# A graph-attention kernel: its first layer as h times W and then attention for every pair, and w_heads times a_heads on VectorE

**Trace summary.** How to read it: one execution, slowest core, us unless ns; L and a number is a source line. 1 busy time by engine, 2 the same in 40 slices (tenths; PEclk the granted TensorE clock), 3 DMA queues, 4 the chain that set the end, 5 groups by cost and what they waited for, 6 DMA issues and landing times.

```text
span 135.5 us, 2540 instructions; the slowest of 8 cores (134.1 to 135.5 us)
## 1 busy us (share of the span) xinstructions
PE 128.0 (94%) x810; PEld 100.8 (74%) x810; DVE 89.6 (66%) x245; ACT 86.9 (64%) x220; POOL 84.3 (62%) x116
## 2 busy tenths in 40 slices
PE   4999999999999999999999999999999799997990
PEld 1354774534797998799999899998997578885750
DVE  1203507987744599995376794887838989759880
ACT  3227849989899979994684676559635767241310
POOL 2300600276369789899779947999998778412810
PEclk9999999999999999999999999999999999999999
DMA  4899998000000000000000000000000001000122
GB/s 97 250 238 357 316 259 290 19 0 5 0 0 5 0 2 0 0 5 0 0 0 0 7 0 0 0 2 5 0 0 0 5 0 77 0 0 0 77 83 79
DMA packets 3005, 7.38 MB, mean 54 GB/s; under 512 B 432, under 2 KB 816, under 8 KB 2864
## 3 DMA queue, kind: packets, MB, share of 16 engines
q1 hardware_dynamic: 2992, 7.22, 17.9%
HBM read 6.17 MB, written 1.05 MB: 53 GB/s over the span
## 4 chain that ended last, share of the span: by engine, by line
PE 85%; POOL 8%; DVE 2%; issue 2%; ACT 1%; POOLq 0%; ACTq 0%
PE ps L1175 72%; PE ps L1158 6%; PE ps L1312 3%; POOL late L486 2%; POOL lend L465 2%; PE ps L1270 2%; PE ps L1436 1%; POOL late L481 1%; POOL h_lo L458 1%; POOL wo L514 1%; PE ps L1344 1%; DVE wo L776 1%; PE ps L1395 1%; DVE late L843 1%; POOL c_rs L435 0%
## 5 line engine op out<-in xcount | busy, mean ns | idle before, releaser
L458 POOL TENSOR_TENSOR h_lo<-lend,h_hi 128x512 fp32r<-128x512 f32 x12 | 15.6, 1301 | 0.8 <-ACT h_hi L1006 0.8
L1175 PE MATMUL ps<-lend,ht_full 128*128 128x512 f32 x32 | 15.0, 601 | 0.0
L1175 PE MATMUL ps<-wo_hi,h_hi 128*128 128x256 f32 x48 | 14.1, 293 | 0.0
L1175 PE MATMUL ps<-wo_hi,h_lo 128*128 128x256 f32 x48 | 13.4, 279 | 0.0
L1175 PE MATMUL ps<-wo_lo,h_hi 128*128 128x256 f32 x48 | 13.4, 279 | 0.0
L432 POOL TENSOR_SCALAR a_ve<-a_mv 128x2 f32<-128x2 f32 x4 | 0.8, 191 | 20.1 <-DVE a_mv L616 20.0
L465 POOL TENSOR_SCALAR lend<-lend 128x512 f32<-128x512 f32 x16 | 10.5, 655 | 3.7 <-ACT lend L951 3.5
L974 ACT ACTIVATE lend<-lend,zm 128x128 f32<-128x128 f32 x32 | 12.4, 401 | 0.0
L1158 PE MATMUL ps<-ident_bf 128*128 128x512 bf16 x30 | 10.2, 466 | 1.9 <-POOL ident_bf L412 1.9
L502 POOL TENSOR_TENSOR lend<-lend,zr 128x512 f32<-128x512 f32 x8 | 8.5, 1061 | 5.0 <-DVE zr L697 4.9
L951 ACT ACTIVATE lend<-ps 128x512 f32<-128x512 f32 x16 | 9.6, 598 | 2.5 <-PE ps L1175 2.3
(11 more groups left out here) (193 smaller groups left out, 396.9 us busy)
## 6 DMA issues: line engine op xcount, KB each, us to landing
lend<-in_all SPq DMA_DIRECT2D x4, 512.0 KB, 7.1
xa<-in_all SPq DMA_DIRECT2D x4, 256.0 KB, 9.1
wo<-in_all SPq DMA_DIRECT2D x1, 1024.0 KB, 12.3
rows_bc<-in_all SPq DMA_DIRECT2D x1, 768.0 KB, 13.7
out<-res SPq DMA_DIRECT2D x3, 256.0 KB, 2.0
l1w_sb<-in_all SPq DMA_DIRECT2D x1, 512.0 KB, 15.6
ffn_sb<-in_all SPq DMA_DIRECT2D x1, 512.0 KB, 16.3
out<-res SPq DMA_DIRECT2D x2, 128.0 KB, 2.7
```

The lines of the kernel that those rows point to most:

```text
L458: pool.tensor_tensor(h2_lo[:, u, :, :].rearrange("p c n -> p (c n)"), h2v[u % 2][:, :], h2_hi[:, u, :, :].rearrange("p c n -> p (c n)").bi ...
L1175: return pe.matmul(out_, lhs, rhs, start=start, stop=stop)
```

**Old kernel.**

- device time, median of 3: 137.5 us (137.18 to 137.6)
- profiled execution, its own time and span: 137.28 us, span 135.5 us
- TensorE matmul busy: 128.0 us, 94%, granted clock 1.00 throughout
- VectorE, ScalarE, GpSimd busy: 89.6, 86.9, 84.3 us
- chain that ended last: TensorE 85%, GpSimd 8%, VectorE 2%
- 20 to 40 us: TensorE, VectorE, ScalarE, GpSimd busy: 20.00, 15.09, 18.92, 8.32 us
- 40 to 100 us: the same: 59.70, 42.59, 44.22, 52.58 us
- 100 to 136 us: the same: 30.19, 27.24, 14.17, 18.69 us
- TensorE idle that another engine ended, whole span: 1.9 us for the identity at the start, and 0.8, 0.6 and 0.5 us late

**Task.**

```python
h = relu(layernorm(x))                          # x: 64 graphs of 128 nodes x 256
Wh = einsum('bnf,hfo->bhno', h, W_heads)        # 4 heads, each 256 x 256
f1 = einsum('bhno,ho->bhn', Wh, a[:, :O]); f2 = einsum('bhno,ho->bhn', Wh, a[:, O:])
e = leaky(f1[..., :, None] + f2[..., None, :])  # masked by adj
heads = elu(einsum('bhnm,bhmo->bhno', softmax(e), Wh))    # concatenated: 128 x 1024
out = elu(the same attention with W_out (1024 x 256), a_out)
y = relu(out @ w1 + b1) @ w2 + b2 + out
x = x + layernorm(y) * gamma + beta
h = relu(layernorm(x)); mi, mj = h @ Wi.T, h @ Wj.T
x = x + deg * (mi + b) + adj @ mj
```

**Modification.** W times a is no longer a matmul. The 16 rows of a arrive as rows, VectorE splits them into three bf16 parts, TensorE spreads each row over all partitions (`spread`, 16 bf16 matmuls), and VectorE takes 16 dot products with W (`head_scores`), then splits the result. The transposed copy of W and its two loads are gone. Pairs 1, 2 and 3 split the transposed h (`ht_high`, `ht_low`) and take h times W in three fp32r matmuls, pair 0 in f32; all pairs then do attention in `h2_early`, with a copy of the product out of PSUM by ScalarE and VectorE. The units `gh_unit` and `h2_unit` and the splits of attention and of attention times h are gone. Pair 0 now also splits its ELU output and does the product with W_out in three matmuls. All four lists, the order of the loads and all bank tables are new. The diff, cut to its core:

```diff
-FULL = 2
-FULL_OUT = 1
+FULL = 1
+FULL_OUT = 0
...
-            load_x(pair(0)); load_cols(); load_heads(0); load_heads(1); load_heads_t(); load_x(pair(1)); load_adj(); load_x(pair(2)); load_out()
-            load_rows(); load_l1w(); load_ffn_weights(); load_x(pair(3)); store(pair(0)); store(pair(1)); store(pair(2)); store_half(pair(3), 0)
+            load_x(pair(0)); load_a_rows(); load_heads(0); load_heads(1); load_x(pair(1)); load_adj(); load_x(pair(2)); load_out(); load_x(pair(3))
+            load_cols(); load_rows(); load_l1w(); load_ffn_weights(); store(pair(0)); store(pair(1)); store(pair(2)); store_half(pair(3), 0)
...
+            rstd1(pair(0)); rstd1(pair(1)); rstd1(pair(2)); rstd1(pair(3)); soft(pair(0), 0); out_low(0); soft(pair(0), 1); out_low(1)
+            soft(pair(1), 0); elu_less(pair(0), 0); soft(pair(1), 1); elu_less(pair(0), 1); h2_low(pair(0), 0); out_low(2); elu_less(pair(0), 2)
+            out_low(3); h2_low(pair(0), 1); elu_less(pair(0), 3); h2_low(pair(0), 2); soft(pair(2), 0); elu_less(pair(1), 0); h2_low(pair(0), 3)
...
-            def wa_copy():
-
-                dve.wait_ge(wa_done, H)
-                dve.tensor_copy(wa[:, :, :, :].rearrange("p c j h -> p (c j h)"), ps[:, WA_BANK, 0:COLS]).then_inc(wa_ready, 1)
-
+            def a_rows_split():
+
+                dve.wait_ge(a_rows_landed, 16)
+                dve.wait_ge(a_zeroed, 1)
+                dve.tensor_copy(a_parts[0:COLS, :], a_rows).then_inc(a_split, 1)
+                dve.wait_ge(a_split, 1)
+                dve.tensor_tensor(a_rest, a_rows, a_parts[0:COLS, :], ALU.subtract).then_inc(a_split, 1)
+                dve.wait_ge(a_split, 2)
+                dve.tensor_copy(a_low, a_rest).then_inc(a_split, 1)
+                dve.tensor_copy(a_parts[STEP:STEP + COLS, :], a_rest).then_inc(a_split, 1)
+                dve.wait_ge(a_split, 3)
+                dve.tensor_tensor(a_parts[2 * STEP:2 * STEP + COLS, :], a_rest, a_low, ALU.subtract).then_inc(a_split, 1)
+
+            def head_scores(hd):
+
+                dve.wait_ge(a_spread, hd + 1)
+                dve.wait_ge(heads_in[hd // 2], 16)
+                for c in range(C):
+                    for j in range(2):
+                        last = dve.tensor_tensor_reduce(head_products[:, hd, c, j, :], ps[:, A_BANK[hd], j * F:(j + 1) * F], wh[:, c, hd, :], 1.0, 0.0,
+                                                        ALU.mult, ALU.add, wa[:, c, j, hd:hd + 1])
+                last.then_inc(wa_ready, 1)
+
+            def wa_split():
+
+                dve.wait_ge(wa_ready, H)
+                dve.tensor_copy(wa_hi[:, :, :, :].rearrange("p c j h -> p (c j h)"), wa[:, :, :, :].rearrange("p c j h -> p (c j h)")).then_inc(wa_ready, 1)
+                dve.wait_ge(wa_ready, H + 1)
+                dve.tensor_tensor(wa_lo[:, :, :, :].rearrange("p c j h -> p (c j h)"), wa[:, :, :, :].rearrange("p c j h -> p (c j h)"),
+                                  wa_hi[:, :, :, :].rearrange("p c j h -> p (c j h)").bitcast(F32), ALU.subtract).then_inc(wa_ready, 1)
 
...
+            def ht_low(p):
+
+                wait(dve, "ht_hi", p)
+                dve.tensor_tensor(ht_lo[p.k][:, :, :], ps[:, HT_BANK[p.k][0], :].rearrange("p (c n) -> p c n", c=C), ht_hi[p.k][:, :, :].bitcast(F32),
+                                  ALU.subtract).then_inc(S["ht_lo"], 1)
...
+            selectors(); norm1_stats(pair(0)); norm1_var(pair(0)); a_rows_split(); head_scores(0); head_scores(1); norm1_stats(pair(1))
+            norm1_stats(pair(2)); norm1_var(pair(1)); norm1_var(pair(2)); head_scores(2); head_scores(3); heads_low(0); ht_low(pair(1)); adj_cast()
+            heads_low(1); f_rows_split(pair(0)); mask_cast(); norm1_stats(pair(3)); wa_split(); norm1_var(pair(3)); wv_odd(pair(0), 1)
...
+            def ht_high(p):
+
+                wait(act, "ht_done", p)
+                act.activation(ht_hi[p.k][:, :, :], ps[:, HT_BANK[p.k][0], :].rearrange("p (c n) -> p c n", c=C), ACT.Copy).then_inc(S["ht_hi"], 1)
...
+            row_selectors(); norm1(pair(0)); ht_copy(pair(0)); wv_even(pair(0), 0); heads_high(0); heads_high(1); norm1(pair(1)); norm1(pair(2))
+            ht_high(pair(1)); out_high(0); ht_high(pair(2)); out_high(1); out_high(2); wv_even(pair(0), 2); wv_even(pair(1), 0); out_high(3)
+            l1w_high(); ffn_high(); score_leaky(pair(0), 0); score_leaky(pair(0), 1); norm1(pair(3)); soft_exp(pair(0), 0); soft_exp(pair(0), 1)
...
-            def heads_products(hd, bank_free=()):
+            def spread(hd, bank_free=()):
 
                 freed(bank_free)
 
                 if hd == 0:
-                    pe.wait_ge(cols_landed, 16)
-                pe.wait_ge(heads_t_in[hd // 2], 16)
-                for c in range(C):
-                    for k in range(C):
-                        last = mm(ps[:, WA_BANK, 0:COLS].rearrange("p (c j h) -> p c j h", c=C, j=2)[:, c, :, hd],
-                                  wh_t[:, hd, k, c * P:(c + 1) * P], a_cols[:, hd, :, k], k == 0, k == C - 1)
-                last.then_inc(wa_done, 1)
+                    pe.wait_ge(rowsel_ready, 1)
+                    pe.wait_ge(a_split, 5)
+                for r in range(4):
+                    last = pe.matmul(ps[:, A_BANK[hd], r * P:(r + 1) * P], rowsel[:, 4 * hd + r, :], a_parts[:, :], start=True, stop=True)
+                last.then_inc(a_spread, 1)
 
 
...
-            def gh_unit(p, u, bank_free=()):
-
-                freed(bank_free)
-
-                b, c = u // 2, u % 2
-                if u == 0:
-                    wait(pe, "h_lo", p)
-                wait(pe, "at_lo", p, b + 1)
-                cols = slice(c * P, (c + 1) * P)
-                three(ps[:, GH_BANK[p.k][u], :], (h_hi[p.e][:, b, cols], h_lo[p.e][:, b, cols]),
-                      (at_hi[p.e][:, b, :], at_lo[p.e][:, b, :]), True, True).then_inc(S["gh_done"], 1)
-
-
             def wv_unit(p, u, bank_free=()):
 
                 freed(bank_free)
 
                 b, half = u // 2, u % 2
-                if p.is_first() and u < 2:
-                    pe.wait_ge(heads_in[half], 16)
-                wait(pe, "ht_copied", p)
                 rows, heads = slice(b * P, (b + 1) * P), slice(half * 2, half * 2 + 2)
-                for c in range(C):
-                    last = mm(ps[:, GH_BANK[p.k][u], :].rearrange("p (h o) -> p h o", h=2), ht_full[p.k][:, c, rows], wh[:, c, heads, :], c == 0, c == C - 1)
-                last.then_inc(S["gh_done"], 1)
+                out_ = ps[:, WV_BANK[p.k][u], :].rearrange("p (h o) -> p h o", h=2)
+                if p.k < FULL:
+                    if p.is_first():
+                        pe.wait_ge(heads_in[half], 16)
+                    wait(pe, "ht_copied", p)
+                    for c in range(C):
+                        last = mm(out_, ht_full[p.k][:, c, rows], wh[:, c, heads, :], c == 0, c == C - 1)
+                else:
+                    if p.k == FULL:
+                        pe.wait_ge(wh_lo_ready, half + 1)
+                    wait(pe, "ht_lo", p)
+                    for c in range(C):
+                        last = three(out_, (ht_hi[p.k][:, c, rows], ht_lo[p.k][:, c, rows]), (wh_hi[:, c, heads, :], wh_lo[:, c, heads, :]), c == 0, c == C - 1)
+                last.then_inc(S["wv_done"], 1)
 
 
             def h2_early(p, u, b, bank_free=()):
...
 
                 wait(pe, "wv_even" if u < 2 else "wv_odd", p, b + 1)
-                wait(pe, "at_hi", p, b + 1)
+                wait(pe, "at_copied", p, b + 1)
                 probs = slice(u * P, (u + 1) * P)
                 for oc in range(C):
                     cols = slice(oc * P, (oc + 1) * P)
-                    last = mm(ps[:, H2_BANK[p.k][u], oc * 2 * P + b * P:oc * 2 * P + (b + 1) * P], wv[p.k][:, b, u, cols],
-                              at_full[p.k][:, b, probs], True, True)
+                    last = mm(ps[:, H2_BANK[p.k][u], oc * 2 * P + b * P:oc * 2 * P + (b + 1) * P], wv[p.e][:, b, u, cols],
+                              at[p.e][:, b, probs], True, True)
                 if b == 1:
...
-            def h2_unit(p, u, oc, bank_free=()):
-
-                freed(bank_free)
-
-                if u == oc == 0:
-                    wait(pe, "gh_lo", p)
-                    if p.k == FULL:
-                        pe.wait_ge(wh_lo_ready, 2)
-                cols = slice(oc * P, (oc + 1) * P)
-                for c in range(C):
-                    last = three(ps[:, H2_BANK[p.k][u], oc * 2 * P:(oc + 1) * 2 * P],
-                                 (wh_hi[:, c, u, cols], wh_lo[:, c, u, cols]),
-                                 (gh_hi[:, c, u, :, :].rearrange("p b n -> p (b n)"),
-                                  gh_lo[:, c, u, :, :].rearrange("p b n -> p (b n)")), c == 0, c == C - 1)
-                if oc == C - 1:
                     last.then_inc(S["heads_done"], 1)
 
...
-                if p.is_first():
-                    pe.wait_ge(wa_ready, 1)
-                wait(pe, "ht_copied", p)
```

(123 more changed lines are left out.)

253 lines of the change are left out of this document (76 added, 177 removed).

**Forecast.** TensorE was taken to bound the kernel until about 100 us; its step changes summed to about 4 us less, perhaps 5, with half a microsecond taken off, giving 133.5 us, between 131.3 and 136.8 us.

**Outcome.** Change in run time: -2.8%.

The changed kernel takes 133.54 us (133.22 to 133.89), the kernel before 137.45 us on the same chip: ratio 0.972, 95% interval 0.969 to 0.975. Its profiled execution has a span of 131.8 us on the slowest core; before it was 135.5 us. Two of the six executions of the last kernel of this study, the changed one with one swap, had two cores of one die at a granted clock of 0.83 and took 146.4 us; such executions are left out of every ratio, and its other four took 132.05 to 132.6 us.

What follows compares the result with a forecast made beforehand.

Steps and rivals of the forecast that it cites:

- the 5 us that it held possible: Whole kernel: about 5 us less instead of 4 if the small attention matmuls pack without their group's gaps.
- Main cause: W times a on TensorE: 32 passes of 3.7 us become 16 bf16 passes, probably near 1 us, minus 2.5 us.
- The first layer: TensorE, h times W and attention: pairs 2 and 3 1.6 us more each, pair 1's h times W 1.7 us less.
- Pair 0's product with W_out: On TensorE: from 7.8 us to 48 matmuls of 0.12 us, minus 2.0 us.
- The score rows: TensorE, three pairs: six short matmuls instead of four long passes give another 0.8 us.
- The tail: Behind 100 us: hangs on the last pair and stays as it is.
- GpSimd and the start: VectorE's chain before the first scores and GpSimd's extra splits, 2.6 us on a busy engine: half a microsecond taken off.
- The other side: VectorE's chain makes wa some 3 us later, GpSimd stalls TensorE mid-kernel by 2.6 us: 139 us; slower given 0.14.

Runs made afterwards that it cites:

- the last kernel of this study: The changed kernel with pair 1's layernorm variance put ahead of pair 2's statistics in VectorE's list: 132.55 us, ratio 0.962 to the kernel before.

**Why the time was right and some of its terms were not.**

The forecast was 133.5 us and the kernel takes 133.54 us, ratio 0.972 (0.969 to 0.975). The direction and the reason hold: TensorE is busy nearly all of the time, and the time follows the length of its list. That the number fits so well is luck: terms missed in both directions. The forecast's own terms add to 3.8 us less and half a microsecond more, which is 134.2 us; 133.5 us leans towards the 5 us that it held possible if the small attention matmuls pack well.

- **Main cause.** W times a left TensorE. Moved alone into the kernel before, it gives 134.08 us against 137.99 us, ratio 0.971 (0.965 to 0.977): as much as the whole change. The forecast gave it 2.5 of some 4 us. The 32 passes step 3.41 us on TensorE and the 16 spreading matmuls 0.95 us, so 2.5 us was right for the passes. The whole list gets 3.15 us shorter: two warm-up matmuls fewer, in whose place the spreading stands, and less marked idle time give 1.2 us on top, and other products step 0.4 us more.
- **The first layer.** The step "1.6 us more for each of pairs 2 and 3, 1.7 us less for pair 1", 1.5 us more in all, failed: the list's share for the first layer falls from 38.99 to 38.01 us. The 128-column attention passes were priced at 0.136 us, the group's busy time over its count (8.7 us for 64). They step 0.115 us in the kernel before (7.37 us for 64) and 0.108 us in the changed one (13.82 us for 128). That group's busy time held overlap with its neighbours, which the forecast took for the step, though it named the possibility.
- **Pair 0's product with W_out.** Forecast 2.0 us less. With this product alone put back to f32 the kernel takes 0.8%, 1.1 us, more (ratio to before 0.980 in place of 0.972), and the product's own steps are 0.65 us of that. The 32 f32 passes were priced at 7.8 us of busy time and step 0.217 us each, 7.0 us; and the fp32r matmuls that replace them were priced at 0.12 us and step 0.128 us on the mean of all pairs (24.61 us for 192), as they step more where another kind of matmul stands ahead of them.
- **The score rows.** Forecast 0.8 us less, measured 0.67 us.
- **What the forecast left out.** The groups that the change leaves as they are step 44.94 us in place of 46.31 us, with the same matmuls; the largest part is in transposes (6.03 to 5.26 us). With W times a moved alone they stay at 46.33 us, and with all but W times a changed they fall to 44.87 us, so the rest of the change brings it. I take it for gaps that the new orders took away; which order or bank does it wasn't tried.
- **The tail.** Forecast to stay as it is. From the last product with W_out to the last result it takes 30.77 us in place of 30.45 us, and the last store landed 0.4 us later behind that result (2.78 against 2.36 us, mean of eight cores; 2.35 us in the changed kernel with pair 1's variance taken ahead of pair 2's load, so this part comes and goes). So of 4.9 us that the kernel is ahead at the last product with W_out, the mean span keeps 4.1 us.
- **GpSimd and the start.** Half a microsecond was taken off for GpSimd's four more splits and VectorE's chain at the start. GpSimd costs nothing that shows: with pair 0's W_out product in f32, which also drops the four splits, the kernel is 1.1 us slower, about as much as TensorE's list is longer, 1.2 us. VectorE's dot products show no cost by themselves either: no marked wait of TensorE is for them, and the first score rows come at 16.65 us in place of 20.32 us, mean of eight cores. What VectorE did cost was an order nobody priced: pair 1's variance behind pair 2's load. TensorE waits there on the seven cores on which that load is late. The swap of the two alone gives ratio 0.962 in place of 0.972, so this stall hid 1.0% of the gain.
- **The other side.** The forecast's way to a slower kernel was a late W times a and a fuller GpSimd, 139 us. Neither came. A kernel of that time did come up, for another reason: W times a moved alone with pair 2's statistics behind the last dot products took 139.15 us, as TensorE ran dry for 2.9 us on every core and the granted clock fell on seven of eight, to 0.50 on the slowest.

So the measured 0.972 is W times a and a rest whose gain a stall hides in part. In the changed kernel as it stands, all but W times a is worth 0.4% (ratio 0.996). With pair 1's variance taken ahead of pair 2's load, the rest alone gives 0.980 and all of the change 0.962. What stays open: 0.971 times 0.980 is 0.952, and 0.962 (0.959 to 0.965) was measured, so 1.0% is missing in the times. The two parts' intervals, 0.6% and 0.8% to either side, just reach that far. TensorE's list lengths do add (3.15 and 2.89 us, 6.08 us together), and so do the mean spans of the eight cores (3.1 and 2.5 us, 5.6 us together).

**What to carry to other kernels.**

Price a pipelined matmul by the step from one start to the next within its own run of rows; a group's busy time over its count is too high when the group is interleaved with others. When work leaves the engine that bounds the kernel, look at what it covered: its place has to be filled by work that is ready, or the gain goes, as it did here when the 2.9 us wait stood in that place (139.15 us in place of 134.08 us). In an in-order list, put nothing that is needed soon behind an instruction that waits for a load, even if that instruction is short.

**What the hardware showed that I had not expected.**

- In the kernel with W times a moved alone and pair 2's statistics behind the last dot products, TensorE of the slowest core was busy 1.74 of 4 us from 16 to 20 us, and the granted clock was 0.50, the lower of its two levels, in the next 4 us and 0.68 in the 4 us behind. A pass of 512 columns stepped about 0.83 us there (four in 3.32 us) against 0.44 us once the clock was back at 1.00 (four in 1.77 us). With pair 2's statistics ahead of the last dot products the same work took 134.08 us in place of 139.15 us, so the 2.9 us of waiting and what followed cost 5.1 us. The Trainium skill's page "TensorE: Matmul & The Clock Gate", section "HAM oscillation — how this bites in real kernels", tells of matmul stretches that start at half clock because a wait for data lies ahead of each; the trace agrees on seven cores. On core 4 the clock stayed at 1.00 behind the same wait of 2.9 us, with 1.60 of 4 us busy. Its span is 134.2 us, that of core 2 is 137.2 us: an estimate of 3 us for the clock, on top of the wait. In the changed kernel a marked wait of 0.64 us, 3.26 of 4 us busy, left the clock at 1.00; with W times a put back on TensorE, a wait of 0.9 us was followed by 0.67 on the slowest core.
- A VectorE dot product of 128x256 from PSUM takes 0.42 us, 0.34 us from start to start, with an accumulator read of 0.08 us behind each; 16 of them took 5.7 us of an engine that in the kernel before had been busy 3.24 of the 10 us from 10 to 20 us.
- In the trace of before, the first fp32r matmul of 256 columns behind matmuls of another kind steps 0.21 us (58.05 to 58.26 us), the next 0.12 us.
- When the first x lands differs by core: TensorE's first h W matmul starts between 8.57 and 9.50 us in the kernel before, so a shift of 1 us at the start of one core is no sign of a change.
